# Chebyshev convolutions with the weights applied ahead of the second product, and features kept by rows

## The diff under test

With z = A (x W1 + 2 T1 W2) + x (W0 - W2) the sum is the same. The first Chebyshev pass multiplies its chunk with the weights (`rows`, 8 matmuls) and splits that result for the second; there one matmul of 512 columns (`own_rows`) adds x (W0 - W2) to the same bank. The bank then holds the result by rows, so the bias is one value per partition, ELU reads the bank, and the result goes to `ht`; four transposes bring it to nodes by rows. The last pass adds the residual from `xt` by rows, and normalization reads the transposed rows in bank 6. The store of x2 to HBM and its reload are gone.

```diff
             def rows(c):
...
                     elif kind == "cheb1":
-                        last = nc.tensor.transpose(o, t1t[:, node], ident[:, :])
+                        w = w2_s[:, p // 2 - 1]
+                        nc.tensor.matmul(o, conv_in[p][:, node], w[:, 1, :], start=True, stop=False)
+                        last = nc.tensor.matmul(o, agg_s[:, cut], w[:, 2, :], start=False, stop=True)
+                    elif kind == "cheb2":
+                        last = nc.tensor.transpose(o, ht[:, node], ident[:, :])
                     else:
-                        w = w2_s[:, (p - 3) // 2]
-                        nc.tensor.matmul(o, xt[:, node], w[:, 0, :], start=True, stop=False)
-                        nc.tensor.matmul(o, t1t[:, node], w[:, 1, :], start=False, stop=False)
-                        last = nc.tensor.matmul(o, agg_s[:, cut], w[:, 2, :], start=False, stop=True)
+                        last = nc.tensor.transpose(o, rs[:, t, :], ident[:, :])
+            def own_rows(c):
...
+                nc.tensor.matmul(psum[:, c % 2, :], w2_s[:, p // 2 - 1, 0, :], conv_in[p][:, k * CH:(k + 1) * CH],
+                                 start=False, stop=False)
...
-                if c >= 1 and g == (1 if kind_of(c - 1) in ELU_KINDS else 0):
+                if g == 1 and kind_of(c) in ELU_KINDS:
+                    own_rows(c)
+                if c >= 1 and g == (4 if kind_of(c - 1) in ELU_KINDS else 0):
                     rows(c - 1)
-                if c >= 1 and g == 6 and kind_of(c - 1) in XT_KINDS and kind_of(c - 1) != "cheb2f":
+                if c >= 1 and g == 6 and kind_of(c - 1) in ("in", "l1"):
                     columns(c - 1)
...
VectorE, stage0, stage1, stage2:
+                if kind == "cheb2":
+                    ve.wait_ge(elu_out, upto(ELU_KINDS, c))
+                    nc.vector.scalar_tensor_tensor(ht[:, cut], row(ns), -1.0, row(rs), ALU.add, ALU.add)\
+                      .then_inc(h1_done, 1)
+                if kind == "cheb2f":
+                    ve.wait_ge(z_read, upto(ELU_KINDS, c))
+                    steps.inc(nc.vector.tensor_tensor(row(rp), row(rs), xt[:, cut], ALU.add))
...
+                if kind_of(c) == "cheb2f":
+                    ve.wait_ge(elu_out, upto(ELU_KINDS, c))
+                    nc.vector.scalar_tensor_tensor(row(rs), row(ns), -1.0, row(rp), ALU.add, ALU.add).then_inc(r_ready, 1)
...
+            def stage2(c):
+                ve.wait_ge(y_ready, c + 1)
+                moments(state[0], bank_rows, TPC, mv_free=c % NCH)
...
ScalarE (elu is called after the high half of tile 1 of the next chunk; before, of tile 5):
             def elu(c):
+                act.wait_ge(mm_done, NG * (c + 1))
+                nc.scalar.activation(row(ns), psum[:, c % 2, :], ACT.Relu, scale=-1.0, bias=nb2_s[:, conv])\
+                  .then_inc(elu_neg, 1)
+                nc.scalar.activation(row(rs), psum[:, c % 2, :], ACT.Relu, bias=b2_s[:, conv]).then_inc(z_read, 1)
+                nc.scalar.activation(row(ns), row(ns), ACT.Exp, scale=-1.0).then_inc(elu_out, 1)
...
ScalarE, behind the last pass:
             scaled(CHUNKS - 2)
+            elu(CHUNKS - 1)
             key_high(0, 0)
+            columns(CHUNKS - 2)
             key_high(0, 1)
-            columns(CHUNKS - 2)
             key_high(0, 2)
-            elu(CHUNKS - 1)
```

More of the change, by code:

```diff
@@ L40, in build_gnn_stack @@
     ACT_KINDS = ("in", "l1", "cheb1")
-    DVE_KINDS = ("l1", "cheb2", "cheb2f")
-    XT_KINDS = ("in", "l1", "cheb2", "cheb2f")
+    DVE_KINDS = ("l1",)
+    XT_KINDS = LN_KINDS
     ELU_KINDS = ("cheb2", "cheb2f")
-    STORE_PASSES = (1, 5)
-    XR_PASSES = (1, 5)
+    STORE_PASSES = (5,)
     def kind_of(c):
@@ L94, in build_gnn_stack @@
             xt = sb_a("xt", [P, N])
-            t1t = sb_a("t1t", [P, N])
+            ht = sb_a("ht", [P, N])
             tmp_r = sb_a("tmp_r", [P, 4, TPC, D])
@@ L106, in build_gnn_stack @@
             b1_s = sb_a("b1_s", [P, D])
-            b2_s = sb_a("b2_s", [P, 2, D])
+            b2_s = sb_a("b2_s", [P, 2])
+            nb2_s = sb_a("nb2_s", [P, 2])
             om_a = sb_a("om_a", [P, 1])
@@ L136, in build_gnn_stack @@
         rsum = sb("rsum", [P, 2])
-        x2_d = nc.dram_tensor("x2_d", [N, D], fp32, kind="Internal").ap()
         x3_d = nc.dram_tensor("x3_d", [N, D], fp32, kind="Internal").ap()
@@ L146, in build_gnn_stack @@
         out_s = scr[:, 1]
-        res = t1t[:, :].rearrange("p (t d) -> p t d", d=D)
+        res = ht[:, :].rearrange("p (t d) -> p t d", d=D)
+        conv_in = {2: xt, 3: xt, 4: ht, 5: ht}
         x0 = xt[:, :].rearrange("p (t d) -> p t d", d=D)
@@ L219, in build_gnn_stack @@
         post = sem("post")
-        elu_in = sem("elu_in")
+        z_read = sem("z_read")
+        r_ready = sem("r_ready")
+        h1_done = sem("h1_done")
+        w_made = sem("w_made")
         elu_out = sem("elu_out")
         elu_neg = sem("elu_neg")
-        ns_free = sem("ns_free")
         var_ready = sem("var_ready")
@@ L232, in build_gnn_stack @@
         xr_made = sem("xr_made")
-        xr_in = [sem("xr_in0"), sem("xr_in1")]
         xr_used = sem("xr_used")
@@ L471, in multiply @@
                     else:
-                        pe.wait_ge(agg_dve, upto(DVE_KINDS, c - 2))
+                        pe.wait_ge(z_read, upto(ELU_KINDS, c - 2))
                 pe.wait_ge(low_made, T + 1)
@@ L482, in multiply @@
                 last.then_inc(mm_done, 1)
+            def own_rows(c):
+                p, k = divmod(c, NCH)
+                if p == 3:
+                    pe.wait_ge(xt_done, upto(XT_KINDS, NCH + k))
+                else:
+                    pe.wait_ge(h1_done, k + 1)
+                nc.tensor.matmul(psum[:, c % 2, :], w2_s[:, p // 2 - 1, 0, :], conv_in[p][:, k * CH:(k + 1) * CH],
+                                 start=False, stop=False)
             def rows(c):
@@ L488, in rows @@
                     pe.wait_ge(agg_dve, upto(DVE_KINDS, c))
+                elif kind == "cheb2":
+                    pe.wait_ge(h1_done, k + 1)
+                elif kind == "cheb2f":
+                    pe.wait_ge(r_ready, k + 1)
                 else:
                     pe.wait_ge(agg_act, upto(ACT_KINDS, c))
+                if kind == "cheb1":
+                    pe.wait_ge(w_made, 1)
+                    if p == 2:
+                        pe.wait_ge(xt_done, upto(XT_KINDS, NCH + k))
+                    else:
+                        pe.wait_ge(h1_done, k + 1)
                 wait_some(pe, y_used, c)
@@ L503, in rows @@
                     elif kind == "cheb1":
-                        last = nc.tensor.transpose(o, t1t[:, node], ident[:, :])
-                    else:
-                        w = w2_s[:, (p - 3) // 2]
-                        nc.tensor.matmul(o, xt[:, node], w[:, 0, :], start=True, stop=False)
-                        nc.tensor.matmul(o, t1t[:, node], w[:, 1, :], start=False, stop=False)
-                        last = nc.tensor.matmul(o, agg_s[:, cut], w[:, 2, :], start=False, stop=True)
+                        w = w2_s[:, p // 2 - 1]
+                        nc.tensor.matmul(o, conv_in[p][:, node], w[:, 1, :], start=True, stop=False)
+                        last = nc.tensor.matmul(o, agg_s[:, cut], w[:, 2, :], start=False, stop=True)
+                    elif kind == "cheb2":
+                        last = nc.tensor.transpose(o, ht[:, node], ident[:, :])
+                    else:
+                        last = nc.tensor.transpose(o, rs[:, t, :], ident[:, :])
                 last.then_inc(y_ready, 1)
@@ L516, in columns @@
                 else:
-                    pe.wait_ge(ys_ready, upto(XT_KINDS, c))
+                    pe.wait_ge(ys_ready, upto(LN_KINDS, c))
                 wait_some(pe, xt_done, upto(XT_KINDS, c - 1))
@@ L628, in build_gnn_stack @@
         SWEEP_STEPS = NO * OT - 1
-        POST_STEPS = {"in": 2, "l1": 4, "cheb1": 0, "cheb2": 2, "cheb2f": 5}
+        POST_STEPS = {"in": 2, "l1": 4, "cheb1": 0, "cheb2": 0, "cheb2f": 3}
         H_STEPS = (1, 5)
@@ L743, in row_scales, with weights @@
                 steps.wait()
+            def weights():
+                nc.vector.tensor_scalar(nb2_s[:, :], b2_s[:, :], -1.0, None, ALU.mult)
+                nc.vector.tensor_tensor(w2_s[:, :, 0, :], w2_s[:, :, 0, :], w2_s[:, :, 2, :], ALU.subtract)
+                nc.vector.tensor_scalar(w2_s[:, :, 2, :], w2_s[:, :, 2, :], 2.0, None, ALU.mult).then_inc(w_made, 1)
             def moments(steps, src, tiles, mv_free=None):
@@ L761, in aggregate @@
             def aggregate(c):
-                kind = kind_of(c)
                 cut = slice(c % NCH * CH, (c % NCH + 1) * CH)
                 ve.wait_ge(xt_done, upto(XT_KINDS, NCH * (c // NCH) - 1))
[L765 to L774, removed]
+                ve.wait_ge(agg_act, upto(ACT_KINDS, c))
+                nc.vector.scalar_tensor_tensor(agg_s[:, :], xt[:, cut], om_a[:, :], agg_s[:, :],
```

(95 more changed lines are left out.)

## What the kernel has to compute

```python
x = LN(x + (A/deg_r) x W_in + (A.T/deg_c) x W_out)          # layer 0
x = LN(x + relu(inv_deg * (a A + (1-a) I) x W.T + b))       # layer 1

def cheb_conv(x, L, W, b):                                  # layer 2, twice, each with elu
    Tx0, Tx1 = x, L @ x
    Tx2 = 2.0 * (L @ Tx1) - Tx0
    return Tx0 @ W[0] + Tx1 @ W[1] + Tx2 @ W[2] + b
x = LN(x + elu(cheb_conv(elu(cheb_conv(x, A, W0, b0)), A, W1, b1)))

x = LN(x + agnn2(x, A))      # layer 3: two layers of masked cosine attention
```

## Baseline

| what | value |
|---|---|
| median of three runs | 2424.14 us (2423.68 to 2425.11) |
| profiled execution: own time, span | 2428.72 us, 2426.9 us |
| TensorE matmul busy | 2345.4 us, 97% |
| VectorE busy | 2101.4 us, 87% |
| ScalarE busy | 1597.0 us, 66% |
| granted TensorE clock, mean | 0.986 |

### Its profile

How to read it: one execution, slowest core, us unless ns; L and a number is a source line. 1 busy time by engine, 2 the same in 40 slices (tenths; PEclk the granted TensorE clock), 3 DMA queues, 4 the chain that set the end, 5 groups by cost and what they waited for, 6 DMA issues and landing times. The chain is left out here.

```text
span 2426.9 us, 33634 instructions
## 1 busy us (share of the span) xinstructions
PE 2345.4 (97%) x12800; PEld 1961.6 (81%) x12800; DVE 2101.4 (87%) x2720; ACT 1597.0 (66%) x1975; POOL 329.6 (14%) x331
## 2 busy tenths in 40 slices
PE   7999999999999999999999979999999799999997
PEld 3565788777788888888888859999999689999996
DVE  6988899999988888888888988888888689999995
ACT  5655567666777766677767656666666566666664
POOL 1000010244300000000023320111111211111111
PEclk9999999999999999999999989999999899999999
DMA  9877799999999989899999754444444355555540
GB/s 360 331 272 297 278 351 358 341 362 342 359 389 376 381 329 342 330 376 379 375 343 341 292 200 143 148 147 144 146 144 145 89 173 153 151 148 149 151 136 14
DMA packets 109551, 623.75 MB, mean 257 GB/s; under 512 B 12240, under 2 KB 14544, under 8 KB 52048
## 3 DMA queue, kind: packets, MB, share of 16 engines
q1 hardware_dynamic: 104752, 608.22, 70.0%
q0 software_dynamic: 4640, 13.38, 1.6%
HBM read 613.16 MB, written 8.39 MB: 256 GB/s over the span
## 5 line engine op out<-in xcount | busy, mean ns | idle before, releaser
L642 DVE TENSOR_TENSOR low_ring<-raw_ring,high_ring 128x2048 fp32r<-128x2048 f32 x384 | 874.1, 2288 | 126.2 <-ACT high_ring L1121 121.2
L1121 ACT ACTIVATE high_ring<-raw_ring 128x2048 fp32r<-128x2048 f32 x384 | 735.5, 1916 | 267.0 <-PE psum L481 256.0
L479 PE MATMUL psum<-high_ring,xs 128*128 128x512 f32 x1536 | 609.7, 397 | 21.3 <-DVE low_ring L642 21.3
L481 PE MATMUL psum<-high_ring,xs 128*128 128x512 f32 x1536 | 600.1, 391 | 0.0
L480 PE MATMUL psum<-low_ring,xs 128*128 128x512 f32 x1536 | 600.1, 391 | 0.0
L1236 ACT ACTIVATE pt_h<-psum 128x512 fp32r<-128x512 f32 x512 | 295.3, 597 | 285.8 <-PE psum L576 274.8
L946 DVE TENSOR_TENSOR pt_l<-psum,pt_h 128x512 fp32r<-128x512 f32 x512 | 341.1, 686 | 111.0 <-ACT pt_h L1236 104.5
L564 PE MATMUL psum<-pt_h,xs 128*128 128x256 f32 x2048 | 422.8, 290 | 2.3 <-DVE pt_l L946 2.2
L479 PEld LDWEIGHTS psum<-high_ring,xs 128*128 128x128 f32 x1536 | 289.4, 188 | 91.1 <-DVE low_ring L642 24.7
L564 PEld LDWEIGHTS psum<-pt_h,xs 128*128 128x128 f32 x2048 | 335.2, 190 | 12.3 <-DVE pt_l L946 7.6
L481 PEld LDWEIGHTS psum<-high_ring,xs 128*128 128x128 f32 x1536 | 289.3, 188 | 61.5
(11 more groups left out here) (157 smaller groups left out, 2041.5 us busy)
## 6 DMA issues: line engine op xcount, KB each, us to landing
raw_ring<-in_adj_t_dram SPq DMA_DIRECT2D x384, 1024.0 KB, 5.0
ring<-in_adj_dram SPq DMA_DIRECT2D x256, 512.0 KB, 3.8
ring<-in_adj_dram SPq DMA_DIRECT2D x31, 2048.0 KB, 8.2
x_d<-tmp_r POOLq DMA_DIRECT2D x16, 256.0 KB, 5.9
ring<-in_adj_dram SPq DMA_DIRECT2D x2, 1024.0 KB, 6.9
xr<-x_d POOLq DMA_DIRECT2D x8, 256.0 KB, 6.3
h_d<-hy POOLq DMA_DIRECT2D x16, 128.0 KB, 2.3
x_s<-x_d POOLq DMA_DIRECT2D x16, 128.0 KB, 4.6
```

Source lines behind the costliest of these rows:

```text
L479: nc.tensor.matmul(o, x_high, high[:, j, :], start=(u == 0), stop=False)
L481: last = nc.tensor.matmul(o, x_low, high[:, j, :], start=False, stop=(u == NT - 1))
L642: nc.vector.tensor_tensor(flat(low_tile(T)), raw_tile(T), flat(high_tile(T)).bitcast(fp32), ALU.subtract).then_inc(low_made, 1)
L1121: nc.scalar.activation(flat(high_tile(T)), raw_tile(T), ACT.Copy).then_inc(high_made, 1)
```

## Forecast, written ahead of the run

TensorE was taken to set the pace in the six adjacency passes. About 3 us saved in the first convolution and 3 us of VectorE's waits in the last pass, the rest nothing, gave 2418.5 us (2410 to 2427).

## Timing with the edit

Change in run time: +0.21%.

The changed kernel takes 2430.11 us (median of 11 runs) against 2424.11 us: ratio 1.0021, 95% interval 1.0013 to 1.0029. It is slower by 6 us.

What follows compares the result with a forecast made beforehand.

Steps and rivals of the forecast that it cites:

- The x2 store and reload: Storing x2 to HBM and reloading it was claimed to be off the chain, so removing both changes nothing.
- The first convolution: TensorE's inserted work falls from 3.3 to 3.0 us per chunk; eight chunks save about 3 us.
- Eight weight matmuls: TensorE, each chunk of the first convolution after the change: eight FP32 128-column matmuls at 0.22 us each, 1.7 us.
- The second convolution: Second transposes stay, so TensorE saves nothing; last pass: VectorE loses about two 512-wide operations per chunk, worth 3 us.
- The strongest way to the other side: Three 0.61 us ScalarE operations together delay third tile's split; TensorE stalls 0.6 us in 16 chunks; 2430 us; slower 0.12.
- The turn to attention: ELU now stands ahead of the key splits, perhaps 1 us against; last chunk's rows come earlier; nothing net.

## Afterwards

### Why the forecast was wrong

The forecast was 2418.5 us (2410 to 2427) from 2424; measured were 2430.1. The main cause is in the second pass, which the change hardly touches: with the store of x2 taken out of GpSimd's queue, its next operation, the residual copy (an addition of 128 x 512 elements), starts 1.3 us ahead of VectorE's normalization of the chunk, where it stood 2.2 us behind that start, and holds the normalization up by 1.0 us in seven more of the pass's eight chunks. The pass grows from 197.0 to 203.6 us. Moving the copy late again, without the store, gives 197.3 us and a kernel of 2421.9 us; moving it early in the kernel before gives 203.2 us and 2432.1 us (2425.8 with nothing moved, timed beside it).

Point by point:

- "The x2 store and reload were off the chain: nothing." This step failed. In the second pass the store's traffic cost next to nothing (197.3 us without it, with the copy late, and 197.0 with it), but the store was a wait in GpSimd's queue, and it set when the copy behind it ran. That is worth 6.6 us of the 11.6 us between forecast and result. The reload, in the last pass, was not run apart.
- The first convolution saves about 3 us on TensorE. Right for the inner chunks: one goes from 22.23 to 23.56 us in the first pass (+1.33) and from 24.93 to 23.17 us in the second (-1.76), 0.43 us a chunk, 3.4 us in eight. At the edges of the passes some of it is lost: its two passes and the first chunk of the next, which carries its last chunk's work, come to 2.2 us less. Eight weight matmuls were put at 1.7 us and took 1.69.
- The second convolution saves nothing on TensorE, and 3 us of VectorE's waits come back in the last pass. The first half held, the second did not in the kernel as it stands: the pass's inner chunks fell from 25.9 to 24.87 us, by 1.0 and not by the 1.33 that the first pass grew. With two operations of the last pass spread (one ScalarE split and one VectorE split, each one tile later) they fall to 23.8 us, and the pass from 194.4 to 188.4.
- The strongest way to the other side was said to be the ELU's three ScalarE operations in a row, a stall of 0.6 us in each of 16 chunks, 2430 us (its parts, 2418.5 + 9.6 + 1, add up to 2429.1). The time came out so by another sum. In the first convolution's second pass the same three operations cost next to nothing (the third tile takes 2.88 us, and 2.82 us where nothing delays it), since the wide matmul, two records 0.43 us apart, stands ahead of that tile and gives some 0.86 us of room (an estimate from the two records). In the last pass a fourth operation stands behind them, and with the VectorE operations in a row the loss is 1.0 us a chunk, 6.0 us in all; which of the two engines costs how much of it is not shown. Where no wide matmul stands ahead of the third tile, in the first chunk of the third Chebyshev pass, the three operations alone do stall TensorE: the second tile takes 3.59 us and not 2.72, and the timeline of TensorE after the change shows the wait for the third tile's low half:

```profile
1026.89 0.47 PE L482 MATMUL psum<-high_ring,xs 128*128 128x512 f32 x1 [0.71 <-DVE low_ring L669]
```

- The turn to attention was put at nothing net. From the start of the last tile to the first attention matmul on `pt_h` it takes 50.6 us and not 52.6, so 2 us came back there. That stretch also holds the last chunk's weights, twelve matmuls before and four transposes after (2.6 and 0.36 us), so what the turn itself gave is open. It goes with this that the kernel with the copy late is a little faster than the kernel before, though both take as long from the first to the last tile (1157.2 and 1157.1 us).

So the work that was counted on TensorE was counted rightly, and the gain was given back twice, 6.6 us and 6.0 us, each shown alone and both together: with the copy late and the two operations spread the kernel takes 2416.3 us, 0.41% below the kernel before as timed beside it (2425.8 us), and inside the forecast range. What was missing was one question: which instruction on each queue now runs at another time, and beside what.

### What to carry to other kernels

When an instruction is removed, look at what stood behind it in the same queue: a store that waits for a result also holds back what follows, and that order may be what keeps two engines apart. Where VectorE feeds the engine that sets the pace, place GpSimd's additions behind the stretch in which VectorE is late (here that gave 6.3 us in one pass), and spread post-processing over tiles so that no tile's split waits for more than its slack. Compare the starts of like tiles in the two traces, pass by pass: it found in one table what busy times and the wait view left nearly invisible.

### What the runs showed of the hardware

VectorE and GpSimd held each other up here. A GpSimd addition of two 128 x 512 tensors took 2.50 us when it met the normalization (`tensor_scalar`, one tensor from memory), whose first operation of 128 elements then took 1.32 us instead of 0.34 and ended within 0.1 us of the addition (531.27 + 1.32 against 530.00 + 2.50 us). The Trainium skill's page "SBUF — State Buffer", section "Who interferes with whom", says that VectorE in a mode that uses two ports contends with GpSimd for a shared pair of memory ports, which the one that issues first holds for its whole instruction, with the other blocked, and that `tensor_scalar` can enter such a mode. The longer operation and its end agree with that; whether this `tensor_scalar` ran in such a mode no row shows.

Put behind the normalization, the same addition took 7.25 us, and VectorE's subtractions beside it, of two tensors each, kept their 2.28 us. It ended 0.08 us behind the start of the first VectorE operation after a gap of 1.08 us in that engine's work. There the order of issue alone does not decide: the addition started at 532.22 us, and VectorE operations that started at 533.23 and 533.83 us were not held up. Which of two kinds of VectorE operation wins against a waiting addition was not measured by itself.
